# Transposed operands of a fused attention and quantised feed-forward block: VectorE 4-byte blocks and 128-byte loads in place of DMA transpositions

## The edit

The rows x of the first stage are transposed by TensorE (through PSUM and a copy by ScalarE) and no longer by DMA. Quantised rows, hidden rows and codes are put into an order in which VectorE transposes blocks of 32x32 4-byte words before they are stored; they are loaded with plain DMAs, four for each operand, in runs of 32 words (128 bytes). Products read the codes with a step of four bytes instead of two. Only 4 of the 32 "abs" chunks of the gate weights, not 16, are done in the first stage; the weight work of the attention stage is spread by its megabytes over an estimate of time, no longer by steps. The load of mu also waits until the last softmax denominators have been read. There are six chunk buffers, not seven. The stores of s_n move from the queue of GpSimd to that of SyncE.

```diff
-NB = 7
+NB = 6
-LN_ABS = 16
+LN_ABS = 4
+MB = {"abs": 0.52, "code": 0.65, "mean": 0.0}
 def attn_order():
...
-                while unit < min(len(units), len(units) * step // (every - 12)):
+                while unit < len(units) and moved + loads[unit] <= sum(loads) * now / (whole - 24.0):
...
     def sync(self, e):
-            e.wait_ge(self.gp["gp_xb"], t + 1)
-            e.dma_start(out=self.xnfm.rearrange("p (c t) -> p c t", c=ND)[:, :, 128 * t:128 * t + 128],
-                        in_=self.xb[t % 2].rearrange("t (c p) -> t c p", c=ND),
-                        transpose=True).then_inc(self.d["d_xT%d" % (t % 2)], 16)
-            self.sp_loads(e, min(t + 1, LN_ABS))
+            e.dma_start(out=nv[t - 2], in_=self.nb[t % 2].bitcast(I32)).then_inc(self.d["d_n%d" % (t % 2)], 16)
+            self.sp_loads(e, max(0, min(t - 8, NB)))
...
-            e.dma_start(out=self.mg.rearrange("p (c t) -> p c t", c=4)[:, c:c + 1, :],
-                        in_=self.s_mg[:, 128 * c:128 * c + 128].rearrange("t (c p) -> t c p", c=1),
-                        transpose=True).then_inc(self.d["d_mgT"], 16)
+            self.sp_wT(e, self.mg, self.s_mg, q, "d_mgT")
...
         e.wait_ge(self.pe["pe_pv"], self.N_PV)
-        e.dma_start(out=self.mu.rearrange("p (c t) -> p c t", c=4),
-                    in_=self.s_mu.rearrange("t (c p) -> t c p", c=4), transpose=True).then_inc(self.d["d_muT"], 16)
+        e.wait_ge(self.d["d_rbc"], 32 * 16)
+        for q in range(4):
+            self.sp_wT(e, self.mu, self.s_mu, q, "d_muT")
...
+                mdv = self.s_md.rearrange("(s g i) (c q k) -> s q i c g k", s=4, i=32, q=4, k=32)
+                for q in range(4):
+                    e.dma_start(out=self.md.bitcast(I32)[32 * q:32 * q + 32, 2048 * k:2048 * k + 2048].rearrange("i (c g k) -> i c g k", c=2, k=32),
+                                in_=mdv[k, q]).then_inc(self.d["d_mdT"], 16)
...
-                e.dma_start(out=self.n2T[par].rearrange("p (c t) -> p c t", c=NO),
-                            in_=self.s_n2[128 * s:128 * s + 128, :].rearrange("t (c p) -> t c p", c=NO),
-                            transpose=True).then_inc(self.d["d_n2T%d" % par], 16)
+                n2v = self.s_n2.rearrange("(t b i) (w q k) -> t q i w b k", b=4, i=32, q=4, k=32)
+                for q in range(4):
+                    e.dma_start(out=self.n2T[par].bitcast(I32)[32 * q:32 * q + 32, :].rearrange("i (w b k) -> i w b k", b=4, k=32),
+                                in_=n2v[s, q]).then_inc(self.d["d_n2T%d" % par], 16)
...
     def sp_nT(self, e, t):
+        nv = self.s_n.rearrange("(t b i) (w q k) -> t q i w b k", b=4, i=32, q=4, k=32)
+        for q in range(4):
+            e.dma_start(out=self.nT[t % 4].bitcast(I32)[32 * q:32 * q + 32, :].rearrange("i (w b k) -> i w b k", b=4, k=32),
+                        in_=nv[t, q]).then_inc(self.d["d_nT%d" % (t % 4)], 16)
+    def sp_wT(self, e, codes, stored, q, sem):
+        e.dma_start(out=codes.bitcast(I32)[32 * q:32 * q + 32, :].rearrange("i (c g k) -> i c g k", c=2, k=32),
+                    in_=stored.rearrange("(g i) (c q k) -> q i c g k", i=32, q=4, k=32)[q]).then_inc(self.d[sem], 16)
     def tensor(self, e):
+        mg = self.mg.bitcast(F8).rearrange("p (c t o) -> p c o t", c=2, o=4)
+        n2T = [tile.rearrange("p (c h t l) -> p c h l t", c=8, h=2, l=2) for tile in self.n2T]
...
+    def pe_xT(self, e, t):
+        e.wait_ge(self.gp["gp_xb"], t + 1)
+        if t >= 2:
+            e.wait_ge(self.act["act_xT"], t - 1)
+        bank = self.P[4 + t % 2][:].bitcast(BF16)
+        for c in range(ND):
+            ins = e.transpose(bank[:, 128 * c:128 * c + 128], self.xb[t % 2][:, 128 * c:128 * c + 128], self.ident)
+        ins.then_inc(self.pe["pe_xT"], 1)
     def scalar(self, e):
+                e.wait_ge(self.pe["pe_xT"], t + 1)
+                e.copy(out=self.xnfm.rearrange("p (c t) -> p c t", c=ND)[:, :, 128 * t:128 * t + 128],
+                       in_=self.P[4 + t % 2][:].bitcast(BF16).rearrange("p (c t) -> p c t", c=ND)).then_inc(self.act["act_xT"], 1)
     def vector(self, e):
+                for h in range(2):
+                    own.inc(e.tensor_scalar(out=self.nq.rearrange("t (c h p l) -> t h c p l", c=2, h=2, l=2)[:, h],
+                                            in0=self.xt[t % 4].rearrange("t (c p h l) -> t h c p l", c=2, h=2, l=2)[:, h],
+                                            scalar1=MAGIC, scalar2=None, op0=ALU.subtract))
...
+                e.transpose(out=self.nb[t % 2].bitcast(I32), in_=self.nq.bitcast(I32)).then_inc(self.dve["dve_nb"], 1)
     def dve_quant(self, e, t):
+            e.transpose(out=self.n2b[hf].bitcast(I32), in_=self.nq2.bitcast(I32)).then_inc(self.dve["dve_n2b"], 1)
     def dve_code(self, e, w, c):
+        own.inc(e.tensor_scalar(out=self.cq.bitcast(F8), in0=chunk, scalar1=self.wsv[w], scalar2=None,
+                                op0=ALU.mult, saturate=False))
+        own.settled(e)
...
+        e.transpose(out=self.wqm[done % 4].bitcast(I32), in_=self.cq.bitcast(I32)).then_inc(self.dve["dve_code"], 1)
```

More of the change, by code:

```diff
@@ L13 @@
 F8 = mybir.dt.float8e4
+I32 = mybir.dt.int32
 AF = mybir.ActivationFunctionType
@@ L115, in attn_order @@
     units, unit = attn_units(), 0
+    loads = [sum(MB[kind] for kind, *_ in group) for group in units]
+    moved = 0.0
     keyss = {(s, qh): sorted({k for loc in range(2) for k in PLAN[(head(s, loc), qh)]})
              for s in range(8) for qh in range(2)}
-    every = sum(len(k) for k in keyss.values())
-    step, projs, now = 0, 0, 0.0
+    projs, now = 0, 0.0
     def proj(s):
@@ L138, in spent @@
     def spent(s, qh, key):
-        us = 0.35
+        act, pe = 0.0, 0.2 + (17.0 / (len(keyss[(s, 0)]) + len(keyss[(s, 1)])) if s < 7 else 0.0)
         for loc in range(2):
@@ L143, in spent @@
             if st is not None:
-                us += sum(0.17 + 0.00083 * (q1 - q0) for q0, q1, _ in st["exps"])
-        return us
+                act += sum(0.17 + 0.00083 * (q1 - q0) for q0, q1, _ in st["exps"])
+                pe += 0.06 + 0.00042 * (st["whi"] - st["wlo"])
+        return max(act, pe) + 0.2
+    whole = sum(spent(s, qh, key) for (s, qh), keys in keyss.items() for key in keys)
     for s in range(8):
@@ L156, in attn_order @@
                         order.append(("score", s, qh, loc) + key)
-                step, done = step + 1, done + 1
+                done += 1
                 now += spent(s, qh, key)
@@ L166, in attn_order @@
                     order.extend(units[unit])
+                    moved += loads[unit]
                     unit += 1
@@ L226, in make_consts @@
     m01 = (np.arange(128)[:, None] <= np.arange(128)[None, :]).astype(BFNP)
-    return eb, m01
+    return eb, m01, np.eye(128).astype(BFNP)
 class Sig:
@@ L259, in __init__ @@
         self.y = d("y", [L, D], F32, kind="ExternalOutput").ap()
-        self.s_n = d("s_n", [L, D], BF16).ap()
+        self.s_n = d("s_n", [L, D // 2], I32).ap()
         self.s_rec = d("s_rec", [16, 2, 1024], F32).ap()
         self.s_acc = d("s_acc", [L, D], F32).ap()
[L264 to L268, removed]
+        self.s_mg = d("s_mg", [INNER, D // 4], I32).ap()
+        self.s_mu = d("s_mu", [INNER, D // 4], I32).ap()
+        self.s_md = d("s_md", [INNER, D // 4], I32).ap()
+        self.s_n2 = d("s_n2", [L, INNER // 2], I32).ap()
+        eb_np, m01_np, id_np = make_consts()
         self.c_eb = nc.inline_tensor(eb_np, name="c_eb")
         self.c_m01 = nc.inline_tensor(m01_np, name="c_m01")
+        self.c_id = nc.inline_tensor(id_np, name="c_id")
         self.wsrc = [self.w_gate.rearrange("(t p) f -> t p f", p=128),
@@ L275, in __init__ @@
                      self.w_down.rearrange("(t p) (s f) -> s t p f", p=128, s=4)]
-        self.wdst = [self.s_mg.rearrange("(t p) f -> t p f", p=128),
-                     self.s_mu.rearrange("(t p) f -> t p f", p=128),
-                     self.s_md.rearrange("(t p) (s f) -> s t p f", p=128, s=4)]
+        self.wdst = [w.rearrange("(t p) f -> t p f", p=128) for w in (self.s_mg, self.s_mu, self.s_md)]
         self.memory()
@@ L283, in memory @@
         nc = self.nc
-        ar = nc.alloc_sbuf_tensor("ar", [128, 106160], BF16)
+        ar = nc.alloc_sbuf_tensor("ar", [128, 106416], BF16)
         def b(off, cols, parts=128):
@@ L331, in memory @@
         self.junk = b(WS + 2048, 1024)
+        self.cq = b(WS + 3072, 512)
         self.wv = b(A, 8192)
@@ L335, in memory @@
         self.xn = [f(OU + 2048 * i, 1024) for i in range(2)]
+        self.ident = b(PB, 128)
+        self.nq = b(PB + 128, 1024)
         self.xb = [b(RB + 1024 * i, 1024) for i in range(2)]
@@ L355, in memory @@
         self.h2 = [f(WO, 4096), f(QK, 4096)]
+        self.nq2 = b(PB, 2048)
         self.n2b = [b(RB + 2048 * i, 2048) for i in range(2)]
@@ L396, in sync @@
         xv = self.x.rearrange("(t p) d -> t p d", p=128)
-        for t in range(4):
+        nv = self.s_n.rearrange("(t p) f -> t p f", p=128)
```

(123 more changed lines are left out.)

16 lines of the change are left out of this document (6 added, 10 removed).

## What the kernel has to compute

```python
def _act_quant(x):
    scale = 127.0 / jnp.clip(jnp.max(jnp.abs(x), axis=-1, keepdims=True), 1e-05)
    xq = jnp.clip(jnp.round(x * scale), -128.0, 127.0) / scale
    return xq
def _weight_quant(w):
    scale = 1.0 / jnp.clip(jnp.mean(jnp.abs(w)), 1e-05)
    return jnp.clip(jnp.round(w * scale), -1.0, 1.0) / scale
def _bitlinear(x, w):
    return jnp.einsum('bsi,oi->bso', _act_quant(x), _weight_quant(w))

# x [8, 2048, 1024], w_in [1024, 3072], w_out [1024, 1024]
# w_gate, w_up [4096, 1024], w_down [1024, 4096], all float32
xn = (x - mean(x)) / sqrt(var(x) + 1e-5)
q, k, v = heads(xn @ w_in + b_in)                    # 16 heads of 64
scores = q @ k.T / 8 + slope[h] * (kpos - qpos)      # causal
attn = softmax(scores) @ v @ w_out + b_out
ffn = _bitlinear(silu(_bitlinear(xn, w_gate)) * _bitlinear(xn, w_up), w_down)
y = x + attn + ffn
```

## The kernel as it stood

| | before |
|---|---|
| time, median of 3 runs | 1358.36 us (1353.92 to 1374.68) |
| profiled execution, its time and the span of its slowest core | 1357.66 us, 1356.1 us |
| spans of its eight cores | 1319.9 to 1356.1 us |
| busy in the span: PE, DVE, ACT, POOL | 86%, 52%, 38%, 9% |
| DMA moved, mean rate | 232.32 MB, 171 GB/s |
| DMA packets, of these under 512 B | 232531, 174704 |
| one "abs" pass of ScalarE over 128x1024 (L739) | 1071 ns |
| one last pass of "code" (L971) | 764 ns |
| gate and up products (L567), down products (L585) | 443.2 and 222.0 us of PE time |

### One profiled run, no edit

The page is one execution under the profiler, slowest core; times in us unless marked ns, Lnnn a source line. Parts: engine busy times, 40 slices in busy tenths (PEclk is TensorE's granted clock), DMA queues, the critical chain, the costliest instruction groups (busy, mean ns, idle before and its releaser), DMA issues.

```text
span 1356.1 us, 18785 instructions; the slowest of 8 cores (1319.9 to 1356.1 us)
## 1 busy us (share of the span) xinstructions
PE 1171.7 (86%) x5176; PEld 479.1 (35%) x5176; DVE 702.2 (52%) x1231; ACT 515.7 (38%) x941; POOL 124.0 (9%) x187
## 2 busy tenths in 40 slices
PE   1888778669859888395999999999999999999996
PEld 0323323223313222032344444444444444444442
DVE  4775444576756765421145568767758234512121
ACT  2666778659846767240165412211120111000000
POOL 3122020121121011000000000000000000000000
PEclk9989989979978987597999999999999999999998
DMA  9998954969975558979357535754518343387762
GB/s 192 243 225 225 237 129 130 270 178 273 297 199 153 174 168 144 148 125 216 156 147 224 197 105 139 192 173 142 155 62 219 80 109 109 53 212 178 209 183 83
DMA packets 232531, 232.32 MB, mean 171 GB/s; under 512 B 174704, under 2 KB 189424, under 8 KB 232432
## 3 DMA queue, kind: packets, MB, share of 16 engines
q1 hardware_dynamic: 197952, 176.31, 50.4%
q0 software_dynamic: 32176, 46.42, 15.0%
q10 hardware_dynamic: 2304, 8.39, 1.8%
HBM read 151.13 MB, written 50.46 MB: 149 GB/s over the span
## 4 chain that ended last, share of the span: by engine, by line
PE 61%; DMA 14%; DVE 8%; issue 7%; SPq 4%; ACT 4%; POOL 1%; DVEq 0%; ACTq 0%; POOLq 0%
PE pb L567 31%; PE pb L585 15%; PE pb L631 5%; PE pb L663 4%; DMA ar<-s_rec 4%; PE pb L647 3%; DMA ar<-w_gate 3%; DMA s_rec<-ar 3%; PE pb L548 2%; SPq L416 2%; ACT ar L752 2%; DMA ar<-ar 2%; DVE ar L803 1%; DVE ar L967 1%; DVE ar L846 1%
## 5 line engine op out<-in xcount | busy, mean ns | idle before, releaser
L567 PE MATMUL pb<-ar 128*128 128x512 fp8e4 x2048 | 443.2, 379 | 2.8 <-DVE ar L896 1.8
L752 ACT ACTIVATE ar<-pb,ar 128x512 bf16<-128x512 f32 (+3 forms) x522 | 264.4, 604 | 135.6 <-PE pb L647 133.1
L567 PEld LDWEIGHTS pb<-ar 128*128 128x128 bf16 x2048 | 200.1, 98 | 244.2 <-issue 3.5
L585 PE MATMUL pb<-ar 128*128 128x512 fp8e4 x1024 | 222.0, 379 | 3.1 <-DMA ar<-s_n 2.6
L663 PE MATMUL pb<-ar 128*65 128x512 bf16 (+3 forms) x502 | 148.6, 371 | 87.3 <-DVE ar L803 47.9
L727 ACT ACTIVATE ar<-pb,ar 128x512 f32<-128x512 f32 x128 | 88.0, 688 | 352.3 <-PE pb L567 352.3
L896 DVE SCALAR_TENSOR_TENSOR ar<-pb,ar 128x512 f32<-128x512 f32 x128 | 95.6, 749 | 165.9 <-PE pb L567 165.9
L585 PEld LDWEIGHTS pb<-ar 128*128 128x128 bf16 x1024 | 100.0, 98 | 124.6 <-issue 4.5
L631 PE MATMUL pb<-ar 128*128 128x512 bf16 x512 | 142.6, 408 | 0.0
L647 PE MATMUL pb<-ar 64*128 64x512 bf16 (+3 forms) x502 | 112.1, 370 | 14.9 <-ACT ar L752 10.6
L739 ACT ACTIVATE ar<-ar 128x1024 bf16<-128x1024 f32 x96 | 102.8, 1071 | 42.9 <-DMA ar<-w_gate 39.1
(11 more groups left out here) (80 smaller groups left out, 621.3 us busy)
## 6 DMA issues: line engine op xcount, KB each, us to landing
ar<-w_gate SPq DMA_DIRECT2D x64, 512.0 KB, 7.6
ar<-w_up SPq DMA_DIRECT2D x64, 512.0 KB, 5.4
ar<-w_down SPq DMA_DIRECT2D x64, 512.0 KB, 6.8
ar<-x SPq DMA_DIRECT2D x32, 512.0 KB, 6.0
s_n<-ar POOLq DMA_DIRECT2D x32, 512.0 KB, 5.0
ar<-s_rec POOLq DMA_DIRECT2D x32, 256.0 KB, 6.4
s_acc<-ar ACTq DMA_DIRECT2D x16, 512.0 KB, 6.0
ar<-s_acc SPq DMA_DIRECT2D x16, 512.0 KB, 5.9
```

Of the source, the lines that this page charges most:

```text
L567: ins = e.matmul(self.P[g % 6][:], self.nT[t % 4][:, 128 * c:128 * c + 128], codes[:, c // 2, c % 2, 512 * oc:512 * oc + 512], start=(c == ...
L585: ins = e.matmul(self.P[6 + half][:], self.n2T[s % 2][:, 128 * c:128 * c + 128], md[:, c // 2, c % 2, 512 * half:512 * half + 512], start= ...
L752: ins = e.activation(out=self.p_sb[loc][at["ring"]][:, q0 - 512 * j:q1 - 512 * j], in_=self.P[at["bank"]][0:128, q0 - st["wlo"]:q1 - st["w ...
```

## Measured

Run time went up by 3.1%.

The kernel became slower. It took 1398.5 and 1402.2 us, against 1353.9 to 1363.3 us before: ratio 1.0308, 95% interval 1.0218 to 1.0398.

What follows compares the result with a forecast made beforehand. Taken as limits: DMA, then VectorE, in the first stage; TensorE in the feed-forward stage, with its last loads just hidden. Sum: 1358 - 17 - 14 + 8 + 6, about 1342 us, range 1305 to 1412.

Steps and rivals of the forecast that it cites:

- dear packets: End of feed-forward: a 128-byte packet costs 30 ns or more, kernel about 1410 us; slower by over 2% had chance 0.30.
- the feed-forward stage is TensorE's, so nothing is won there; what can be lost is the end: Feed-forward stage: no gain; 12 down tiles of 13.84 us against 10.3 to 16.3 us of DMA, taken as just hidden.
- 12 to 23 ns: Last down tiles: time of a 128-byte packet; a tile's 8192 packets take 6 to 12 us, beside 4.3 us other traffic.
- the feared rival: Last twelve down tiles: packets of 30 ns or more, 19.7 us a tile, 70 us added; slower by over 2%: 0.30.
- the term of 6 us: Loading the last quarter of md, then the first n2T, and the longer quantisation cost 6 us.
- the term of 17 us: First stage: VectorE becomes the limit instead of DMA, 6.3 us a tile instead of 7.4, some 17 us saved over 16.
- VectorE's added work: First stage: VectorE's own transposition adds about 1 us per tile (estimate) to about 5.3 us.
- the term of 14 us: After attention: the last denominators return in about 8 us instead of 22.21, as mu waits for them; 14 us saved.
- 8 were allowed: Attention: 12 moved "abs" passes and code transpositions add about 25 us of engine work, 8 us counted on the path.

## Review

### Why the prediction was wrong

The prediction was 1342 us, a gain, with a loss only if 128-byte packets were dear. The kernel took about 1400 us. That lies within the stated range of 1305 to 1412 us by luck: the upper end stood for dear packets, and these did not come.

**Main cause: reading the codes with a step of four bytes.** The change also lays the weight codes out so that the products of the feed-forward stage stream them with a step of four bytes instead of two. Each of the 3072 products of 512 columns then takes 225.0 ns instead of 215.8, together 28.3 us of the 40.7 us by which the profiled span grew. With that step alone put into the kernel before, its feed-forward stage grew from 669.4 to 697.2 us and the kernel took 1385.0 us; with the step alone taken out of the changed kernel, it took 1374.3 us instead of 1398 to 1402. The step of the loaded operand (the rows) changes nothing: undone alone, the kernel took 1396 to 1398 us.

**The step of the prediction that failed** is "the feed-forward stage is TensorE's, so nothing is won there; what can be lost is the end". It looked for losses only in waits, and took the 13.84 us of a down tile as given, so its sum had no term for slower products. In a stage where TensorE is hardly ever idle (5.8 us of 669.4 before), whatever lengthens each product is paid in full. The diff showed the changed step, the prediction did not speak of it, and the page of the profile showed the share at stake: 665 us of products.

**The range of code addresses read per product is what counts.** With steps of two, four and eight bytes a product took 215.8, 225.0 and 453.3 ns. At four and eight that is the same 9.0 to 9.1 bytes of a partition's address range per ns; at two the range is half as long, and some other limit near 215.8 ns comes first (in the kernel before, sixteen bf16 products of 512 columns of the q and k projections took 3.46 us from start to next start, 216.3 ns each). All these products had 512 columns, so range and step were not told apart. So the kernel after sits just past a limit, which is why the loss is 4% and not 100%. The Trainium skill, on the page "SBUF — State Buffer" (section "Door 1: The DMA port swizzle"), states lines of 16 bytes and that two accesses to a line are enough for the full rate. The traces agree that reads spread over more lines cost more, but not that two are enough: a step of eight bytes still has two codes in 16 bytes and halved the rate, and a step of four, with four codes, already lost 4%.

**DMA: the size was right, the way into the path was missed.** A 128-byte packet was put at 12 to 23 ns and comes out at 14.3 ns (an estimate from the queue's busy time), so the feared rival, 30 ns or more and 1410 us, did not happen. Behind the slow tiles the loads of the last twelve down tiles were indeed hidden on the slowest core. But with the products at their old pace, the codes read with a step of two bytes, these loads of the hidden rows were late all the same. A load may begin only when the products two tiles before are done, so it has 13.81 us; one whose issue began at 1245.15 us let its products start at 1259.53 us, 14.4 us later. TensorE waited 12.7 us for hidden rows there, 7.1 us of it for the first of them. Loading the same bytes in rows of 8 KB, with codes at two bytes, cut these waits to 0.2 us, and the kernel took 1363.8 us (median) against 1374.3. So runs of 128 bytes cost about 10 us at the old pace; at the new pace slow products covered part of that, and the two costs do not simply add up.

**The start of the down products and the longer quantisation: the term of 6 us came at about 9.** TensorE waits 6.85 us for the first hidden rows, where it waited 2.58 before (idle time in brackets; first before, then after):

```profile
1038.96 13.97 PE L585 MATMUL pb<-ar 128*128 128x512 fp8e4 x64 [2.58 <-DMA ar<-s_n]
```

```profile
1061.80 16.96 PE L617 MATMUL pb<-ar 128*128 128x512 fp8e4 x64 [6.85 <-DMA ar<-s_n]
```

In the 17 us after that wait the granted clock is 0.86 on average (1.00, the higher of its two levels, in the next stretch), and these 64 products take 16.80 us instead of 14.40. The wait for VectorE ahead of the last twelve down tiles, behind the longer quantisation, is 2.70 us instead of 0.50. Together that is 8.9 us, and with the 28.3 us of slower products it makes 37.2 of the 39.4 us by which the stage grew.

**The first stage: the term of 17 us was mis-sized.** The prediction put a tile at 7.4 us before and, with VectorE as the limit, at 6.3 us after. Before, 150 of the 256 products of v, 9.4 of 16 tiles, lie between 35 and 100 us, which is 6.9 us for a tile; over the whole stage, from 27.5 to 131.8 us, it is 6.5 us. After, it is 6.7 us, from 28.0 to 134.5 us, so nothing was won. The relief of the DMA engines is real (share 1.01 to 0.57), and VectorE's added work came as put, about 0.9 us for a tile (a transposition of 0.71 us and two passes of 0.42 us in place of one of 0.69). But VectorE was busy for only 52.60 of 65 us, so it did not set the tile time by its work alone. Which link of that loop now binds was not isolated.

**After attention: the term of 14 us came, and attention took it back.** The wait of 14.2 us for the last denominators ahead of the second half of the output projection, which stood in the kernel before (us in total, times, longest), is gone:

```profile
PE pb L548 <- DVE ar L846: 14.2, 1, 14.2
```

But the scores, from their first to their last, take 464.3 us instead of 448.9, 15.4 us more where 8 were allowed. The first row is of before, the second of after (duration min, median, max in ns; first and last start in us).

```profile
L647 PEld LDWEIGHTS pb<-ar x502: 92/93/113, 137.0 to 585.9; 64*128 64x128 bf16 x168
```

```profile
L689 PEld LDWEIGHTS pb<-ar x502: 92/93/115, 139.7 to 604.0; 64*128 64x128 bf16 x168
```

That this comes from the 12 moved summing passes and the code transpositions is an inference from the diff; the new order of the weight work changed with them, and no run separates the three. With the step of the codes and the 128-byte runs of the hidden rows both undone, the kernel takes as long as before (ratio 1.0031, 0.9997 to 1.0066): on the slowest core, which sets the time, the other parts together won nothing and lost nothing that can be measured.

The other cores lost more. In the profiled execution before, the eight cores waited 0 to 21.9 us for the last denominators, 8.6 us on average, and after none of them did; the time from the first to the last score grew on all eight, on average from 437.7 to 459.9 us. So the mean span of the eight cores grew by 53.4 us (1336.6 to 1390.0), the slowest one's by 40.7, and with the step and the 128-byte runs undone the mean was still 15.0 us above that of before.

### What to carry to other kernels

When a layout changes, first ask with what step each operand of the binding engine is then read, and price it on every product: here four bytes instead of two cost 4% of the stage that had no slack, and eight would have doubled it. A layout that keeps the streamed operand's 512 columns within 1 KB of a partition was free here. A plain load in 128-byte runs must be judged by its time from the first issue to the last landing in the window that its buffers give it, and not by its share of the DMA engines alone.

### What the runs showed of the hardware

- 512 one-byte columns of the streamed operand, read with steps of two, four and eight bytes, took 215.8, 225.0 and 453.3 ns: between four and eight the time goes with the address range, 9.0 to 9.1 bytes per ns in a partition. Other numbers of columns were not tried, nor was a streamed operand of two-byte elements with a step.
- A step of two 2-byte elements in the loaded operand cost nothing: 28.80 us for 128 products with it and 28.91 us without.
- Four loads of 2048 runs of 128 bytes took 7.4 to 9.6 us of SyncE's queue; the same 1 MB as four loads of 32 rows of 8 KB took 1.7 us.
- VectorE's transposition of 32x32 blocks of 4-byte words took 446 ns for 128x256 and 1246 ns for 128x1024 words, as these two rows of the profile after show:

```profile
L1029 DVE STREAM_TRANSPOSE ar<-ar 128x256 int32<-128x256 int32 x96 | 42.8, 446 | 22.8 <-DVE ar L1024 15.8 <-DMA s_md<-ar 6.6
...
L979 DVE STREAM_TRANSPOSE ar<-ar 128x1024 int32<-128x1024 int32 x32 | 39.9, 1246 | 5.4 <-DVE ar L973 5.2
```
